# The last group's two convolutions as one part over both image halves and the seam, and the one before it behind the last transposes

## The edit

The columns are now assigned to the groups so that one strided part covers both halves. Group 0 does conv1 on columns 0 and 1 of the image and 33 and 34; group 1 does five columns of each half, from 2 and from 34; group 7 does six from 27 and six from 59, of which 27 to 32 reach over the seam and the sixth from 59 is padding. For conv2, group 1 does 0 to 3 and 34 to 37, group 2 does six columns from 4 and from 36 (of which VectorE adds six and four), and group 7 eight from 26 and from 58 (eight and six are added). ScalarE, VectorE and the stores go by `pieces`: where the halves differ, one piece for each. On TensorE, conv2 of group 6 is issued behind the last transposes, and on VectorE its `finish` behind the last group's `halo_y_rest`.

```diff
-PADW = SZ + 2
+PADW = SZ + 4
-LAST_CONV1_AT, LAST_CONV2_AT = 3, 7
+LAST_CONV1_AT = 3

-def conv1_parts(i):
+def conv1_part(i):      # column, stride of the halves, columns computed, (left, right) columns kept
     if i == 0:
-        return [(1, 2)]
+        return 0, WS + 1, 2, ((0, 2), (0, 2))
+    if i == 1:
+        return 2, WS, GC + 1, ((0, GC + 1), (0, GC + 1))
     if i < GROUPS - 1:
-        return [(GC * i - 1, GC)]
-    return [(0, 1), (GC * i - 1, GC + 1)]
+        return GC * i - 1, WS, GC, ((0, GC), (0, GC))
+    return GC * i - 1, WS, GC + 2, ((0, GC + 2), (0, GC + 1))

-def conv2_parts(i):
-    if i == 0:
-        return []
+def conv2_part(i):
+    if i == 1:
+        return 0, WS + 2, GC, ((0, GC), (0, GC))
+    if i == 2:
+        return GC, WS, GC + 2, ((0, GC + 2), (2, GC + 2))
     if i < GROUPS - 1:
-        return [(GC * i - 2, GC)]
-    return [(0, 2), (GC * i - 2, GC + 2)]
+        return GC * i - 2, WS, GC, ((0, GC), (0, GC))
+    return GC * i - 2, WS, GC + 4, ((0, GC + 4), (0, GC + 2))

+def pieces(part):
+    col, stride, _, (left, right) = part
+    if left == right:
+        return [(col + left[0], stride, 2, left[1] - left[0], 0, left[0])]
+    return [(col + h * stride + lo, stride, 1, hi - lo, h, lo) for h, (lo, hi) in enumerate((left, right))]

             def conv1(i):
...
-                for lo, n, o in parts_of(banks[B_C1], conv1_parts(i)):
-                    for k, src, shift in taps:
-                        ins = mm(o, toep[:, 0, k, :], flat(halves(src, lo, n, shift)), start=k == 0, stop=k == 4)
+                o = banks[B_C1][:, 0:2 * n * RB].rearrange("p (h k) -> p h k", h=2)
+                for k, src, shift in taps:
+                    ins = mm(o, toep[:, 0, k, :], flat(columns(src, *at, shift)), start=k == 0, stop=k == 4)

             for i in range(GROUPS):
...
-                    if i == GROUPS - 1 and h == LAST_CONV2_AT:
-                        conv2(i - 1)
             window_out_transpose(GROUPS - 1)
+            conv2(GROUPS - 2)
             conv1(GROUPS - 1)
             conv2(GROUPS - 1)

                 halo_y_rest(i)
...
+                if i == GROUPS - 1:
+                    finish(i - 1)
                 halo_z_shift(i)
-                if i > 0:
+                if 0 < i and i != GROUPS - 2:
                     finish(i)
```

More of the change, by code:

```diff
@@ L92, with finished @@
 AX = mybir.AxisListType.X
-def conv1_parts(i):
+def conv1_part(i):
     if i == 0:
-        return [(1, 2)]
+        return 0, WS + 1, 2, ((0, 2), (0, 2))
+    if i == 1:
+        return 2, WS, GC + 1, ((0, GC + 1), (0, GC + 1))
     if i < GROUPS - 1:
-        return [(GC * i - 1, GC)]
-    return [(0, 1), (GC * i - 1, GC + 1)]
-def conv2_parts(i):
-    if i == 0:
-        return []
-    if i < GROUPS - 1:
-        return [(GC * i - 2, GC)]
-    return [(0, 2), (GC * i - 2, GC + 2)]
+        return GC * i - 1, WS, GC, ((0, GC), (0, GC))
[5 more added lines that the diff above has]
+        return GC, WS, GC + 2, ((0, GC + 2), (2, GC + 2))
+    if i < GROUPS - 1:
+        return GC * i - 2, WS, GC, ((0, GC), (0, GC))
[5 more added lines that the diff above has]
+    return [(col + h * stride + lo, stride, 1, hi - lo, h, lo) for h, (lo, hi) in enumerate((left, right))]
+def finished(i):
+    return sum(len(pieces(conv2_part(j))) for j in range(1, i + 1))
 class Chain:
@@ L360, in flat, with columns, whole, in_bank @@
             return t.rearrange("p h w r -> p h (w r)")
[L362 to L379, removed]
+        def columns(t, col, stride, wins, n, shift=0, rows=slice(0, P)):
+            v = t[rows, 1 + col + shift:1 + col + shift + n, :]
+            return bass.AP(v.tensor, v.offset, [v.ap[0], [stride * RB, wins], [RB, n], [1, RB]])
+        def whole(part):
+            return part[0], part[1], 2, part[2]
+        def in_bank(bank, part, piece):
+            n = part[2]
+            wins, cols, h, lo = piece[2:]
+            return bank[:, 0:2 * n * RB].rearrange("p (h k) -> p h k", h=2)[:, h:h + wins, lo * RB:(lo + cols) * RB]
+        def windows(t, at, shift=0, rows=slice(0, P)):
+            t = columns(t, *at, shift, rows)
+            return [t[:, h, :, m * 2 * BL:(m + 1) * 2 * BL] for h in range(at[2]) for m in range(2)]
         def spread(k, of_group):
@@ L446, in store @@
         def store(eng, stored, i):
[L448 to L451, removed]
+            at = finished(i - 1)
+            for col, stride, wins, n, _, _ in pieces(conv2_part(i)):
                 at += 1
                 eng.wait_ge(s_fin, at)
-                dst = out[:, :, :].rearrange("p (h w) r -> p h w r", h=2)[:, :, lo:lo + n, :]
-                eng.dma_start(flat(dst), flat(halves(y_sb, lo, n))).then_inc(stored, 16)
+                dst = out[:, :, :].rearrange("p (h w) r -> p h w r", h=2)[:, :, col:col + n, :] if wins == 2 and stride == WS else None
+                if dst is None:
+                    v = out[:, col:col + n, :]
+                    dst = bass.AP(v.tensor, v.offset, [v.ap[0], [stride * RB, wins], [RB, n], [1, RB]])
+                eng.dma_start(flat(dst), flat(columns(y_sb, col, stride, wins, n))).then_inc(stored, 16)
         @block.sync
@@ L492, in _ @@
                 store(sp, s_st[0], i)
-            sp.wait_ge(s_st[0], 16 * sum(len(conv2_parts(i)) for i in range(GROUPS - 2, GROUPS)))
+            sp.wait_ge(s_st[0], 16 * (finished(GROUPS - 1) - finished(GROUPS - 3)))
         @block.gpsimd
@@ L579, in _ @@
                 gp.memset(t[:, 0, :], 0.0)
-                gp.memset(t[:, PADW - 1, :], 0.0)
+                gp.memset(t[:, 1 + SZ:PADW, :], 0.0)
             gp.memset(halo_z[:, :, :], 0.0)
@@ L603, in _ @@
                 pool.sem_inc(s_res, 1)
-            for i in range(GROUPS - 2):
+            for i in range(1, GROUPS - 2):
                 store(pool, s_st[1], i)
-            pool.wait_ge(s_st[1], 16 * sum(len(conv2_parts(i)) for i in range(GROUPS - 2)))
+            pool.wait_ge(s_st[1], 16 * finished(GROUPS - 3))
         @block.tensor
@@ L849, in conv1 @@
                     pe.wait_ge(s_hza, i)
-                for lo, n, at in beside_parts(i):
-                    for k, src, shift in taps:
-                        for g in range(G):
-                            ins = mm(banks[B_C1X][32 * g:32 * g + 32, at:at + n * 2 * BL], toep_beside[:, k, :],
-                                     windows(src, lo, n, shift)[g], start=k == 0, stop=k == 4)
+                at = whole(conv1_part(i))
+                n = at[3]
+                for k, src, shift in taps:
+                    for g in range(G):
+                        ins = mm(banks[B_C1X][32 * g:32 * g + 32, 0:n * 2 * BL], toep_beside[:, k, :],
+                                 windows(src, at, shift)[g], start=k == 0, stop=k == 4)
                 ins.then_inc(s_c1x, 1)
-                for lo, n, o in parts_of(banks[B_C1], conv1_parts(i)):
-                    for k, src, shift in taps:
-                        ins = mm(o, toep[:, 0, k, :], flat(halves(src, lo, n, shift)), start=k == 0, stop=k == 4)
+                o = banks[B_C1][:, 0:2 * n * RB].rearrange("p (h k) -> p h k", h=2)
+                for k, src, shift in taps:
+                    ins = mm(o, toep[:, 0, k, :], flat(columns(src, *at, shift)), start=k == 0, stop=k == 4)
                 ins.then_inc(s_c1, 1)
@@ L864, in conv2 @@
                 if i >= 2:
[L865 to L871, removed]
+                    pe.wait_ge(s_fin, finished(i - 1))
+                at = whole(conv2_part(i))
+                o = banks[B_C2][:, 0:2 * at[3] * RB].rearrange("p (h k) -> p h k", h=2)
+                for kw in range(3):
+                    mm(o, toep[:, 1, kw, :], flat(columns(z_sb, *at, kw - 1)), start=kw == 0, stop=False)
+                pe.wait_ge(s_hzv, i + 1)
+                mm(o, toep[0:96, 1, 3, :], flat(columns(halo_z, *at, 0, slice(0, 96))), start=False, stop=True).then_inc(s_c2, 1)
             for i in range(GROUPS):
@@ L1058, in relu @@
                 act.wait_ge(s_c1x, i + 1)
[L1059 to L1062, removed]
+                part = conv1_part(i)
+                for col, stride, wins, n, h0, lo in pieces(part):
+                    for k, dst in enumerate(windows(halo_z, (col, stride, wins, n), 0, slice(32, 64))):
+                        g = 2 * h0 + k
+                        src = banks[B_C1X][32 * g:32 * g + 32, lo * 2 * BL:(lo + n) * 2 * BL].rearrange("p (w k) -> p w k", w=n)
                         bias = conv_const(0, slice(32 * g, 32 * g + 32))
@@ L1070, in relu @@
                 act.wait_ge(s_c1, i + 1)
-                for lo, n, o in parts_of(banks[B_C1], conv1_parts(i)):
-                    ins = af(flat(halves(z_sb, lo, n)), o, ACT.Relu, bias=conv_const(0))
+                for piece in pieces(part):
+                    ins = af(flat(columns(z_sb, *piece[:4])), in_bank(banks[B_C1], part, piece), ACT.Relu, bias=conv_const(0))
                 ins.then_inc(s_z, 1)
@@ L1312, in halo_z_shift @@
```

(13 more changed lines are left out.)

## The program it belongs to

```python
def reference(x, ...):
    x = _L0_conv_ref(x, ...)          # attention in 8x8 patches and in 32x32 windows; 64x64 images, 16 channels
    x = _L1_conv_ref(x, w1, b1, w2, b2)
    return x

# end of _L0_conv_ref: the window part of the output, one large product
    wf = _merge(wf) @ Wout_w
    wfeat = wfeat + wf
    out = wfeat.reshape(b, WN, WN, WS, WS, C).transpose(0, 5, 1, 3, 2, 4).reshape(b, C, SZ, SZ)
    return out + x

def _L1_conv_ref(x, w1, b1, w2, b2):
    out = _conv2d_same(x, w1, b1)     # 3x3, 16 -> 16 channels
    out = jax.nn.relu(out)
    out = _conv2d_same(out, w2, b2)
    return out + x
```

## Baseline

| What | Before |
|---|---|
| time, median of 3 runs | 471.24 us (468.16 to 471.55) |
| span of the profiled execution, slowest core (7) | 462.0 us |
| spans of the eight cores | 455.2, 461.1, 461.0, 455.0, 451.9, 458.4, 458.8, 462.0 us |
| PE / DVE / ACT / POOL busy | 81% / 51% / 29% / 18% |
| HBM over the span | 299 GB/s |
| core 7, last wait of the chain for weights | ends at 353.80 us |
| core 2, last wait of the chain for weights | ends at 440.44 us |
| core 7, copy of the last group's product | 440.75 us, takes 0.50 us |
| conv1's passes (L858) in the last group, core 7 / core 4 | 6.57 / 4.02 us |

### Its profile

The page is one execution under the profiler, slowest core; times in us unless marked ns, Lnnn a source line. Parts: engine busy times, 40 slices in busy tenths (PEclk is TensorE's granted clock), DMA queues, the critical chain, the costliest instruction groups (busy, mean ns, idle before and its releaser), DMA issues.

```text
span 462.0 us, 7968 instructions; the slowest of 8 cores (451.9 to 462.0 us)
## 1 busy us (share of the span) xinstructions
PE 372.0 (81%) x3260; PEld 263.4 (57%) x3260; DVE 236.6 (51%) x482; ACT 136.1 (29%) x384; POOL 82.5 (18%) x128
## 2 busy tenths in 40 slices
PE   0485875499999996998969999839667969959986
PEld 0263752267675773765837768538644835836563
DVE  3589999951833725336146172983363062172221
ACT  1136230311514232132232132423353333332330
POOL 5006099970000000000000000600220020031000
PEclk9989797679999997999997999978988988988979
DMA  7998984899999999999999999998999999999700
GB/s 209 340 340 273 327 298 112 267 268 330 324 336 332 325 331 335 334 320 341 335 331 322 342 327 336 326 330 311 315 325 345 338 341 310 336 342 322 276 13 23
DMA packets 37059, 138.46 MB, mean 300 GB/s; under 512 B 5504, under 2 KB 6336, under 8 KB 36256
## 3 DMA queue, kind: packets, MB, share of 16 engines
q1 hardware_dynamic: 35312, 137.14, 90.4%
q0 software_dynamic: 1712, 0.82, 0.7%
HBM read 136.90 MB, written 1.05 MB: 299 GB/s over the span
## 4 chain that ended last, share of the span: by engine, by line
PE 50%; DVE 23%; DMA 22%; issue 2%; ACT 1%; DVEq 0%; ACTq 0%; SPq 0%
PE pb L645 17%; DMA ring<-in_w_k 16%; PE pb L817 7%; PE pb L858 5%; PE pb L706 5%; PE pb L829 4%; DMA out_ring<-in_wout_w 3%; DVE acc L1195 3%; PE pb L868 3%; DMA x_sb<-in_x 2%; DVE y_sb L1291 2%; PE pb L696 2%; DVE xs L438 2%; DVE xc L1154 2%; PE pb L853 2%
## 5 line engine op out<-in xcount | busy, mean ns | idle before, releaser
L706 PE MATMUL pb<-ring,xs 128*32 128x256 f32 x1024 | 69.9, 408 | 8.7 <-DVE xs L443 7.7
L1195 DVE SCALAR_TENSOR_TENSOR acc<-vT,consts,acc 128x528 f32<-128x528 f32 (+1 forms) x64 | 57.8, 903 | 1.7
L645 PE MATMUL pb<-fl_hi,w_hi 128*128 128x512 f32 (+1 forms) x176 | 45.6, 404 | 6.1 <-DVE ring_lo L1145 6.0
L706 PEld LDWEIGHTS pb<-ring,xs 128*32 128x32 f32 x1024 | 30.0, 115 | 33.6 <-issue 10.0
L1145 DVE TENSOR_TENSOR ring_lo<-ring,w_hi 128x1024 fp32r<-128x1024 f32 x22 | 26.9, 1222 | 42.9 <-ACT w_hi L923 42.9
L829 PE MATMUL pb<-out_ring,wfT 128*32 128x320 f32 x512 | 40.6, 443 | 4.1 <-DMA out_ring<-in_wout_w 4.1
L645 PEld LDWEIGHTS pb<-fl_hi,w_hi 128*128 128x128 f32 x176 | 32.5, 204 | 19.9 <-issue 8.7
L645 PE MATMUL pb<-fl_hi,ring_lo 128*128 128x512 f32 (+1 forms) x192 | 43.3, 368 | 0.0
L645 PE MATMUL pb<-fl_lo,w_hi 128*128 128x512 f32 (+1 forms) x176 | 39.0, 363 | 0.0
L1183 DVE TENSOR_REDUCE st<-pb 80x4 f32<-80x512 f32 x8 | 5.5, 687 | 65.3 <-PE pb L676 65.3
L645 PEld LDWEIGHTS pb<-fl_hi,ring_lo 128*128 128x128 f32 x192 | 34.5, 192 | 5.5
(11 more groups left out here) (199 smaller groups left out, 589.9 us busy)
## 6 DMA issues: line engine op xcount, KB each, us to landing
ring<-in_wv_w SPq DMA_DIRECT2D x128, 512.0 KB, 15.8
out_ring<-in_wout_w SPq DMA_DIRECT2D x64, 640.0 KB, 15.8
ring<-in_wqk_w SPq DMA_DIRECT2D x16, 512.0 KB, 17.4
ring<-in_w_k SPq DMA_DIRECT2D x8, 512.0 KB, 13.6
ring<-in_w_q SPq DMA_DIRECT2D x8, 512.0 KB, 15.7
ring<-in_w_v SPq DMA_DIRECT2D x8, 512.0 KB, 15.0
out_p<-in_wout_p SPq DMA_DIRECT2D x4, 1024.0 KB, 13.0
x_sb<-in_x SPq DMA_DIRECT2D x2, 1024.0 KB, 8.9
```

What stands on the lines that cost most here:

```text
L645: ins = mm(o, w[:, f * D:f * D + D], t[:, f, :].rearrange("p (g t) -> p g t", t=GT)[:, :, tok], start=k == 0 and f == 0, stop=k == 2 and f ...
L706: ins = mm(banks[B_WV][WT * j:WT * j + WT, 0:256], xs[:, q, :], w[:, 256 * j:256 * j + 256], start=q == 0, stop=q == WVW - 1)
L1195: done(v.scalar_tensor_tensor(out=fo, in0=fi, scalar=consts[:, DWP + t:DWP + t + 1], in1=fo, op0=ALU.mult, op1=ALU.add))
```

## Timing with the edit

Faster: a run takes 1.1% less time than it did.

The kernel after takes 465.09 us (median of 5 runs, 464.61 to 466.56), the kernel before, timed beside it, 469.85 us (468.16 to 471.55). The ratio is 0.9891 with a 95% interval of 0.9866 to 0.9916, so 1.09% or 5.1 us (0.0109 x 469.85) are gained. In some executions the cores of one die show a lower granted clock and the time is some per cent longer; all ratios here compare executions without that.

The account below looks back on a forecast made before the run. On core 7, the slowest, TensorE and short VectorE and ScalarE steps bound the kernel after the last weights, with a 21 us serial tail; 471.24 - 1.55 (tail savings less early work) - 1.5 (clock) = 468.2 us, range 465.5 to 471.2.

Parts of the forecast that it names:

- the term of the clock: Last conv1: with TensorE's idle time filled, the clock's fall may stay away, up to 3 us on slow cores; 1.5 counted.
- The cap: End of the kernel: other cores, already at full clock and ending at 458 to 459 us, limit the clock's gain.
- The shorter wait ahead of conv1: Tail: group 6's second convolution goes behind the last transposes, columns are added earlier, and conv1 starts 1.4 us sooner.
- One part in conv1: Last conv1: one part of 384 columns replaces 64 and 320; ten passes 3.2 us against 4.02, seam product 0.15; 0.95 together.
- One part in conv2: Last conv2: eight passes of 512 replace 8 of 128 and 8 of 384, saving 0.35 us.
- The work moved to the early groups: Groups 1 and 2: columns leaving the tail add 0.5 and 0.65 us of TensorE, on core 7's chain.
- The forecast's other half: Groups 1 and 2: a core still waiting for weights does not have the added TensorE work on its chain.
- The way to no gain that the forecast named: Clock falls anyway, doubling wider passes, and early groups' work costs more through buffer waits: 472 us; no separate chance given.

## Review

### Why the prediction was partly wrong

The forecast was 468.2 us from 471.24, a gain of 3.05 us or 0.65%; measured were 1.09%, 5.1 us, and 465.09 us lies 0.4 us under the range. (Part of the distance is the kernel before, whose median fell from 471.24 to 469.85 us with two more runs.) The forecast gave 0.76 to a change within 1%; the interval of the gain, 0.84 to 1.34%, spans that line. The direction and the mechanisms were right; the term of the clock was sized at half of what it was, and four smaller ones were off.

**The main cause of the gain is the clock, and this step of the forecast failed.** It said that the fall of TensorE's clock in the last conv1 might stay away, worth up to 3 us on the slow cores, and counted 1.5, as other cores at full clock and ending at 458 to 459 us would cap the gain. Before, TensorE idled for 2.3 us ahead of that conv1, and on five of eight cores the granted clock then fell to 0.50 (1.2 GHz); the stretch from the last eight passes of the window output product to the end of the last `finish`, the tail, took 17.6 us on one of them and 19.0 to 19.3 on the other four, and 16.0 us on a core that kept its clock, a difference of 3.2 us. With TensorE's idle time filled by products that nothing reads, and nothing else changed, all eight cores kept 1.00 and took 16.0 us, and the time fell by 2.6 us (interval 1.3 to 3.9), half of the whole gain. With the new order alone (the second convolution of group 6 behind the last transposes, the narrow part of columns 0 left as it was) all eight kept it as well, and the time fell by 3.7 us (2.4 to 4.9); with the one part alone (the old order, and so the wait) five of eight lost it again, and the time fell by 1.6 us (0.2 to 2.9). Halving was caution, not a reading: five of eight cores had fallen, the three with the longest spans (462.0, 461.1, 461.0 us) among them, and the slowest core sets the time. The cap was misread too. Of the two cores that ended at 458 to 459 us the one at 458.8 had itself fallen (its passes took 6.83 us); the longest span at full clock was 458.4 us, 3.6 under the slowest core, which leaves room for the whole 3.2. The Trainium skill, TensorE: Matmul & The Clock Gate, Part 1, says that a hardware monitor sets this clock by how busy TensorE has recently been; the filled idle time agrees with it, all eight cores at 1.00.

**The shorter wait ahead of conv1: forecast 1.4 us, measured 1.2.** From the last eight passes of the product to conv1 it was 438.32 - 433.07 = 5.25 us on a core that kept its clock and is 450.34 - 446.30 = 4.04 us. The forecast had the transposed columns added 0.97 us behind the product; it is 1.12 us (447.09 to 448.21): 0.44 until the transposes start, 0.58 for them. The eight passes took 0.05 us more.

**One part in conv1: forecast 0.95 us, measured 0.80.** The product for the rows beside the block went from 1.25 to 1.03 us (forecast 0.15 saved), the ten passes from 4.02 to 3.44 us (forecast 3.2). The total of columns is the same, 64 + 320 = 384. What was saved is that ten passes of 64 columns cost more than their columns are worth: a pass of 320 columns starts every 0.53 us on core 7 at half the clock, so ten take 2.67 us at the full one, and ten of 64 would take 0.53; they took 4.02 - 2.67 = 1.35. Of these 0.8 us, 0.24 were not saved: the first pass stands behind a wait in either kernel (0.59 us for it after), and the forecast priced all ten at 0.32.

**One part in conv2: forecast 0.35 us, measured 0.04.** It was 0.94 + 0.22 + 1.94 + 0.66 = 3.76 us and is 2.84 + 0.88 = 3.72. The columns are again the same, 128 + 384 = 512, and the narrow passes were no dearer by the column than the wide ones: the two for the halo took 0.22 us, 0.11 each for 128 columns, as the two of 512 take 0.88 us, 0.44 each. The six ahead of them took 0.94 us, 0.16 each, since the first of them stands behind a wait; that stays with the wide part (2.84 / 6 = 0.47) and was left out of the sum.

**The work moved to the early groups: forecast 1.15 us against the gain; the traces give 1.35.** The second convolution of group 2 went from 1.49 + 0.45 to 2.13 + 0.65 us, the first of group 1 from 1.07 + 2.64 to 1.33 + 2.89 us: 0.84 and 0.51 us. With 4.7 us of useless products put ahead of the second convolutions of groups 1 and 2 the gain was gone, ratio 0.9992 in place of 0.9891, so work there is paid by the slowest core, mostly or in full (4.7 us, give or take 1.8). The forecast's other half, that a core which still waits for weights is spared, was not tried by itself; all eight cores of the kernel after waited for the last weights, and with those products none did, but the time shows no relief.

The sum is then 1.2 + 0.8 + 0.05 + 0.1 (the last `finish`, 0.88 to 0.81 us) = 2.1 us in the tail of any core, less 1.35, plus 3.2 for the clock: 4.0 us. Measured are 5.1 us, interval 3.9 to 6.3, so it fits, at the low end; with the 2.6 us that the filled wait gave in the time it would be 3.4, below it. The rest of 1.1 us is not explained. It may be more than noise: with the one part alone the mean span of the eight cores fell by 1.4 us (interval 0.9 to 1.9), where the same terms (0.9 in the tail, 0.8 for cheaper falls, less 1.35) give 0.4. By the sum, the change without the clock would have brought about 0.8 us. The way to no gain that the forecast named, the clock falling all the same, did not occur in the last conv1 of either profiled execution of the kernel after: its passes took 3.44 us on all sixteen cores.

### What to carry to other kernels

In a serial tail, a wait of TensorE can cost twice: its own length, and where the granted clock falls behind it, more time for what follows; here the conv behind the wait took 8.5 us in place of 5.3. Look at that clock stretch by stretch on every core, count a fall in full if the slowest cores show it, and move independent work into the wait; here even useless work paid. A piece of work that is moved out of the tail is not free just because a wait for weights lies in between: the load can itself be released by the same engine, as here, where 4.7 us of early work cost 4.7 us, give or take 1.8.

### What the runs showed that was not expected

The narrow part (columns 0 of both halves, done by conv1 as a part of their own) does not bring the fall, but all four long falls were seen with it and none without it. On core 1 of before the clock was at 0.50 from about 444.5 to about 451.4 us (by the means 0.56 over 444.30 to 446.30, and 0.90 over 451.00 to 452.80), 6.8 us; on core 1 with the one part alone from about 444.6 to 448.0 us (0.56 over 444.20 to 447.60, 0.88 over 447.60 to 449.40), 3.4 us. With the one part alone the fall cost 1.6 to 1.7 us on all five cores that had it. Before, it cost 3.0 to 3.3 us on four, but 1.7 us on the fifth, core 2, though the narrow part was there. On that core the clock fell later, behind the product for the rows beside the block (1.00 over 445.73 to 446.98, 0.62 over 446.98 to 448.30), with about 1 us of narrow passes left. What makes a fall long or short was not tried.

The same wait of 2.3 us let the clock fall on five cores and left it on three, in both kernels that had it; other cores in each. In the four kernels without it (the kernel after, the new order alone, the filled wait, and the kernel after with more early work) none of eight cores fell in the last conv1.

The same loss stands elsewhere and is still there after the change. The conv1 of group 2 follows some 8.6 us in which the chain goes through VectorE, and on core 7 of before its ten passes, of 256 columns as in group 3, took 4.57 us in place of group 3's 2.36:

```profile
379.30:383.90 4.60, 4.60 (x18) 3.24 (x18) 0.57 (x2) 1.51 (x6) 0.00 (x0) 0.50 1.03 335
```

In the kernel after they took 4.0 to 4.6 us on all eight cores, and those of group 4 3.4 to 3.9 us. That is up to 2.2 us each time; on core 7 of the kernel after the granted clock was 0.51 over 383.80 to 388.30, in this conv1 of group 2.
